# Identity products in a wait, an earlier split of the first shifts, the text residual on VectorE, and another order in the FFN

## What was changed

Before the first scores TensorE executes three 128x128 identity products into the bank of the second scores. The transpose and the split of the first five maxima stand one maximum sooner, on TensorE and VectorE. GpSimd begins to clip the gate weights only after the fifth projection is split. The residual of the text tile is added by VectorE, from PSUM into SBUF, in place of a product with the identity. GpSimd divides the first rstd by 127. In the FFN the orders of VectorE and ScalarE are new, and the rows of tiles 1 and 2 are turned after the third gate/up product of the tile before, not after the second.

```diff
+FIRST_SHIFTS_FILL = 3
@@ tensor, scores
                     if n == 0 and h == 0:
+                        pe.wait_ge(s_q1, 4)
+                        pe.wait_ge(s_r1, 4)
+                        keep_clock(bank[1], FIRST_SHIFTS_FILL)
                         pe.wait_ge(s_pad, 2)
                         pe.wait_ge(s_q1, 5)
                         pe.wait_ge(s_r1, 5)
@@ tensor, the loop over units
                     if r < ALL:
                         rows(r)
+                    if r == GU + 1:
+                        transpose_maxima(0)
...
-                    if r > GU and r % GU == 1 and r < ALL + GU:
+                    if r > 2 * GU and r % GU == 1 and r < ALL + GU:
                         transpose_maxima(r // GU - 1)
...
-                project_rest(1, range(PAIRS - 1))
-                residual(1)
-                project_rest(1, LAST)
+                project_rest(1, range(PAIRS))
...
+                TURN_ROWS = (2, 2)
...
-                        if n == 1 and t < 2:
+                        if t < 2 and n == TURN_ROWS[t]:
                             turn_rows(t + 1)
@@ scalar
-                    A(hc[t], bank[OUTB[1]] if t == 1 else h1[2], ACT.Identity, scale=-1.0, bias=sc[t][:, MEAN:MEAN + 1]).then_inc(s_hc, 1)
+                    A(hc[t], h1[t], ACT.Identity, scale=-1.0, bias=sc[t][:, MEAN:MEAN + 1]).then_inc(s_hc, 1)
...
                 silu(0, 0)
+                silu(0, 1)
                 quantise(1)
-                silu(0, 1)
+                silu(0, 2)
                 rows_out(1)
-                silu(0, 2)
+                silu(0, 3)
                 center(2)
-                silu(0, 3)
-                keep_rows(1)
+                silu(1, 0)
                 quantise(2)
-                silu(1, 0)
-                keep_rows(2)
-                rows_out(2)
                 silu(1, 1)
                 silu(1, 2)
+                rows_out(2)
                 round_hidden(0)
...
                 hidden_out(1)
+                keep_rows(2)
                 round_hidden(2)
@@ gpsimd
                 round_up(2)
+                pool.wait_ge(s_q3, 5)
                 for r in range(PIECES):
                     clip_weights(0, r)
...
                 second_rstd(0)
+                pool.wait_ge(s_frs, 1)
+                g.tensor_scalar(sc[0][:, RSD:RSD + 1], sc[0][:, RS:RS + 1], 1.0 / 127.0, None, ALU.mult).then_inc(s_frd, 1)
@@ vector
                 for r in range(ALL + 2):
+                    if r == GU + 1:
+                        shifts(0)
                     if r < ALL:
                         maximum(r)
...
+                def add_residual(t):
+
+                    dve.wait_ge(s_po, t + 1)
+                    if t == 1:
+                        dve.wait_ge(s_rb, 3)
+                    else:
+                        dve.wait_ge(s_dup, 16)
+                    step(tt(h1[t], bank[OUTB[t]], TX[:] if t == 1 else H0[:, 1, :], ALU.add))
...
-                    step(ts(s(SX), s(AM), s(RS), 1.0 / 127.0, ALU.mult, ALU.mult))
-                    step.settle()
-                    step(ts(s(SX), s(SX), LN_EPS, None, ALU.add))
+                    step(ts(s(SX), s(AM), s(RSD), LN_EPS, ALU.mult, ALU.add))
...
                 row_maximum(0)
-                center(1)
                 first_row_scale()
                 clip_rows(0)
                 first_rows_out()
+                add_residual(1)
+                center(1)
                 row_maximum(1)
                 multiply(0, 0)
+                part_maximum(0, 0, 0, 1)
+                multiply(0, 1)
                 clip_rows(1)
-                multiply(0, 1)
+                add_residual(2)
+                multiply(0, 2)
                 center(2)
-                multiply(0, 2)
+                multiply(0, 3)
                 row_maximum(2)
-                multiply(0, 3)
-                part_maximum(0, 0, 0, 2)
+                multiply(1, 0)
+                part_maximum(0, 1, 1, 3)
                 clip_rows(2)
-                multiply(1, 0)
-                part_maximum(0, 1, 2, 4)
-                hidden_maximum(0, 2)
                 multiply(1, 1)
+                part_maximum(0, 2, 3, 4)
+                hidden_maximum(0, 3)
+                multiply(1, 2)
                 part_maximum(1, 0, 0, 2)
-                multiply(1, 2)
```

More of the change, by code:

```diff
@@ L235, in program @@
         MEAN, VAR, VE, RS, AM, SX, IX, SXG, SXU, AM2, SHS, IH, SHD, UNREAD, AMP = range(15)
+        RSD = 18
         SPARE = 19
@@ L288, in program @@
         s_h1, s_xq, s_xt, s_xe = sem("second_norm_rows"), sem("rows_quantised"), sem("quantised_transposed"), [sem("first_quantised_copied"), sem("quantised_copied")]
-        s_fve, s_frs = sem("second_variances_offset"), sem("second_rstds")
+        s_fve, s_frs, s_frd = sem("second_variances_offset"), sem("second_rstds"), sem("first_rstd_of_127")
         s_rm, s_sx, s_hm, s_sd2 = sem("row_maxima"), sem("hidden_factors"), sem("hidden_maxima"), sem("down_factors")
@@ L629, in project_out, with residual @@
                     return mm(bank[OUTB[t]], a, wo[:, pair, :], start=(pair == 0), stop=(pair == PAIRS - 1))
-                def residual(t):
+                def residual():
                     pe.wait_ge(s_rb, 3)
-                    mm(bank[OUTB[t]], ident, (H0[:, 0, :], TX[:])[t], start=False, stop=False)
+                    mm(bank[OUTB[0]], ident, H0[:, 0, :], start=False, stop=False)
                 at = weighted_at()
@@ L682, in _ @@
                     if n == RESIDUAL_UNIT:
-                        residual(0)
+                        residual()
                 def project_rest(t, pairs):
@@ L1017, in keep_rows @@
                         act.wait_ge(s_xr, 1)
-                    if t < 2:
-                        nc.scalar.copy(h1[t], bank[OUTB[t]]).then_inc(s_hs, 1)
+                    if t == 0:
+                        nc.scalar.copy(h1[0], bank[OUTB[0]]).then_inc(s_hs, 1)
                     else:
@@ L1411, in _ @@
                         down_abs_part(ABS_BY_ACT + ABS_BY_DVE.index(r))
-                    if r > GU and r % GU == 1:
+                    if r > 2 * GU and r % GU == 1:
                         shifts(r // GU - 1)
@@ L1428, in center @@
                 def center(t):
[L1430 to L1436, removed]
+                    rows = bank[OUTB[0]] if t == 0 else h1[t]
+                    if t == 0:
+                        dve.wait_ge(s_po, 1)
+                    else:
                         step.settle()
@@ L1459, in first_row_scale @@
                     s = lambda k: sc[0][:, k:k + 1]
-                    dve.wait_ge(s_frs, 1)
+                    dve.wait_ge(s_frd, 1)
                     step.settle()
-                    step(ts(s(SX), s(AM), s(RS), 1.0 / 127.0, ALU.mult, ALU.mult))
-                    step.settle()
-                    step(ts(s(SX), s(SX), LN_EPS, None, ALU.add))
+                    step(ts(s(SX), s(AM), s(RSD), LN_EPS, ALU.mult, ALU.add))
                     step.settle()
@@ L1529, in finish @@
                     dve.wait_ge(s_dn, t + 1)
-                    dve.wait_ge(s_hs, (1, 2, 4)[t])
+                    dve.wait_ge(s_hs, (1, 1, 3)[t])
                     if t < 2:
```

## The program it belongs to

```python
h = tok_ref(log_dt, B, inv_A_real, A_imag, x, 512)    # (8, 192, 512), a state space kernel
h = concatenate([h, txt], axis=1)                     # 192 state rows, 128 text rows
h = h + attn_ref(layernorm(h), Wq, Wk, Wv, Wo, bo)    # 32 query heads of 16, 8 key heads, softmax
h = h + ffn_ref(layernorm(h), w_gate, w_up, w_down)   # 512 -> 2048 -> 512

def quant_weight(w): scale = mean(abs(w)) + 1e-5; return clip(round(w / scale), -1, 1), scale
def quant_act(x):    s = max(abs(x), axis=-1) / 127 + 1e-5; return clip(round(x / s), -128, 127), s
def qlinear(x, w):   xq @ wq.T * s * scale
def ffn_ref(x, ...): return qlinear(silu(qlinear(x, w_gate)) * qlinear(x, w_up), w_down)
```

## Baseline

| what | value |
|---|---|
| time of the profiled execution, and span of its slowest core | 181.07 us, 178.9 us |
| PE, DVE, ACT, POOL busy | 134.5, 125.0, 120.9, 81.2 us |
| mean granted clock of cores 0 to 7 | 0.952, 1.000, 0.990, 0.952, 0.990, 0.952, 1.000, 0.952 |
| spans of cores 0 to 7 | 178.9, 176.9, 178.8, 177.8, 178.3, 178.7, 177.0, 178.5 us |
| granted clock of core 0 in 66 to 76, 76 to 80, 80 to 84, 84 to 88 us | 1.00, 0.74, 0.83, 1.00 |
| one maximum over two blocks (L1375) | 816 ns mean |
| the spread product of eight matmuls (L503) at 79.48 and at 81.82 us | 1.92 and 1.05 us |
| first gate/up product begins; VectorE idle before its first multiplication | 144.16 us; 2.27 us |
| matmuls busy in 144 to 152, 152 to 160, 160 to 172 us | 7.91, 7.25, 11.60 us |

### Profiler output for the unedited kernel

How to read it: one execution, slowest core, us unless ns; L and a number is a source line. 1 busy time by engine, 2 the same in 40 slices (tenths; PEclk the granted TensorE clock), 3 DMA queues, 4 the chain that set the end, 5 groups by cost and what they waited for, 6 DMA issues and landing times.

```text
span 178.8 us, 3614 instructions; the slowest of 8 cores (176.9 to 178.9 us)
## 1 busy us (share of the span) xinstructions
PE 134.5 (75%) x1400; PEld 77.3 (43%) x1400; DVE 125.0 (70%) x257; ACT 120.9 (68%) x236; POOL 81.2 (45%) x80
## 2 busy tenths in 40 slices
PE   0002100686898979789999998999998999899992
PEld 0002100576787957458334433434334434345542
DVE  1799999999374367995799979742004847889661
ACT  2899999999486266666775765775664146776540
POOL 2002059999963400897408967996000432322000
PEclk9999999999999999969999999999999999999999
DMA  5999999500099999442125100000000000000012
GB/s 135 243 310 313 350 324 352 198 7 4 4 293 281 319 317 268 88 110 68 44 62 239 29 7 3 0 1 5 0 0 0 0 4 0 0 0 0 4 59 88
DMA packets 7488, 20.24 MB, mean 113 GB/s; under 512 B 1136, under 2 KB 4464, under 8 KB 5680
## 3 DMA queue, kind: packets, MB, share of 16 engines
q1 hardware_dynamic: 7392, 19.95, 36.6%
q10 hardware_dynamic: 80, 0.07, 0.1%
HBM read 17.22 MB, written 0.66 MB: 100 GB/s over the span
## 4 chain that ended last, share of the span: by engine, by line
PE 51%; DVE 26%; ACT 6%; issue 6%; POOL 5%; DMA 3%; SPq 0%; DVEq 0%; POOLq 0%; ACTq 0%
PE banks L629 6%; PE banks L573 6%; PE banks L595 5%; PE banks L539 5%; DVE work L301 4%; POOL work L1110 4%; PE banks L598 3%; PE banks L725 3%; PE banks L746 3%; DMA quantised_weights<-params 2%; PE banks L472 2%; PE banks L577 2%; PE banks L729 2%; PE banks L503 2%; DVE maxima L1375 2%
## 5 line engine op out<-in xcount | busy, mean ns | idle before, releaser
L1375 DVE TENSOR_REDUCE maxima<-banks 128x2 f32<-128x640 f32 x40 | 32.3, 816 | 7.9 <-PE banks L539 7.6
L1132 POOL TENSOR_SCALAR quantised_weights<-quantised_weights 128x2048 bf16<-128x2048 int16 x12 | 22.6, 1912 | 0.0
L970 ACT ACTIVATE raw_weights<-banks 128x320 f32<-128x320 f32 x40 | 16.0, 438 | 9.3 <-PE banks L573 5.6
L970 ACT ACTIVATE work<-banks 128x320 f32<-128x320 f32 x40 | 16.8, 440 | 7.4 <-PE banks L573 5.1
L841 ACT ACTIVATE quantised_weights<-raw_weights 128x2048 bf16<-128x2048 f32 x8 | 15.2, 1906 | 0.8 <-DMA raw_weights<-w_up 0.8
L455 PE MATMUL banks<-work 128*32 128x16 f32 x576 | 11.7, 214 | 4.7 <-POOL work L1104 1.6
L1122 POOL TENSOR_SCALAR quantised_weights<-raw_weights,inverse_weight_scales 128x2048 int16<-128x2048 f32 x4 | 7.9, 1976 | 16.1 <-PE banks L517 10.8
L725 PE MATMUL banks<-quantised_weights,raw_weights 128*128 128x512 bf16 x64 | 14.6, 379 | 0.6 <-DVE work L1487 0.5
L434 PE MATMUL banks<-constants 128*128 128x128 f32 x8 | 2.0, 438 | 16.7 <-DVE moments L1247 16.7
L301 DVE TENSOR_TENSOR work<-work,banks 128x768 f32<-128x768 f32 x16 | 14.0, 937 | 0.0
L573 PE MATMUL banks<-work 98*128 98x320 bf16 x48 | 13.4, 303 | 0.5 <-ACT raw_weights L970 0.3
(11 more groups left out here) (247 smaller groups left out, 331.1 us busy)
## 6 DMA issues: line engine op xcount, KB each, us to landing
raw_weights<-w_gate SPq DMA_DIRECT2D x4, 1024.0 KB, 13.6
raw_weights<-w_up SPq DMA_DIRECT2D x4, 1024.0 KB, 23.8
raw_weights<-w_down SPq DMA_DIRECT2D x4, 1024.0 KB, 15.4
work<-work SPq DMA_DIRECT2D x18, 80.0 KB, 6.6
attention_weights<-wq SPq DMA_DIRECT2D x1, 1024.0 KB, 19.2
attention_weights<-wo SPq DMA_DIRECT2D x1, 1024.0 KB, 7.7
quantised_weights<-spreads SPq DMA_DIRECT2D x1, 720.0 KB, 9.2
out<-raw_weights SPq DMA_DIRECT2D x2, 256.0 KB, 2.0
```

The costliest lines, as they stand in the source:

```text
L970: A(dst, bank[h][:, 0:SEQ], ACT.Exp).then_inc(s_e, 1)
L1132: g.tensor_scalar(q_piece[m][r], q_piece[m][r].bitcast(I16), 1.0, -1.0, ALU.min, ALU.max).then_inc(s_w2, 1)
L1375: v.reduce_max(mx[:, 2 * r:2 * r + 2], ps[:, k:k + 2, 0:SEQ], axis=AX.X).then_inc(s_mr, 1)
```

## Forecast, written ahead of the run

A chain through several engines was taken to end the waits of a TensorE otherwise close to full. Gains of 0.6 + 0.5 + 0.5 + 0.9 + 0.5 = 3.0 us, less 0.2, gave 178.3 us, range 176.7 to 179.9.

## Timing with the edit

The kernel now needs 1.3% less time.

The changed kernel takes 179.36 us against 181.32 us for the kernel before, medians of 20 executions each. The ratio is 0.9872, with a 95% interval of 0.9845 to 0.9899. That is 2.3 us of 181.3 at the ratio, or 1.8 to 2.8 us at its ends. The ratios here leave out disturbed executions: those with one die over 1% longer at a lower clock, and those over 1.5% above the fastest of the same kernel.

The account below looks back on a forecast made before the run.

Parts of the forecast that it names:

- the earlier split: First shifts: moving the split ahead of one 0.82 us maximum brings the shift rows' landing forward by about 0.6 us.
- the new FFN order: FFN: SiLU of tile 1 no longer stands behind a quantisation that waited 0.95 us; 0.5 us counted.
- the clock: First shifts: three identity products partly fill TensorE's idle time, after which the clock falls; 0.5 us, half the loss.
- GpSimd's clips beside VectorE's subtraction: First shifts: GpSimd's new wait returns about 1.05 us of VectorE time, half on the path; 0.5 us in the sum.
- The start of gate/up: FFN: text tile's residual product and the statistics leave the road to the first gate product; gate/up starts 0.9 us sooner.
- a fuller VectorE: Deduction of 0.2 us from the summed gain; VectorE gets one added sum of about 0.7 us in the FFN.

Follow-up runs that it names:

- The FFN part alone: Kernel before with only the text residual, the rstd over 127 and the FFN's new orders, attention part unchanged: 181.02 us, ratio 0.9967.

## Looking back

### Why the prediction was right, and which of its steps failed

The forecast was 178.3 us (range 176.7 to 179.9), a gain of 2.8 us, with a chance of 0.90 for faster; 179.36 us and a ratio of 0.9872 came out, a gain of 2.3 us. Direction and range held. That the sum came so close is in part luck: terms that were too large (the earlier split, the new FFN order) made up for one that was too small (the clock).

**The main cause is TensorE's clock, kept by the three identity products.** Before, TensorE stood idle 1.3 us for the first shift rows (the maxima that the queries carry as two extra rows, brought by DMA), and on six of eight cores the granted clock was 0.50 for some microseconds soon after (core 0, 78 to 80 us). The 40 us from the first score product to the last maximum took 41.4 to 42.0 us on those cores and 40.3 to 40.4 us on the two that kept it. With the three products alone added to the kernel before, all eight cores of the profiled execution took 40.3 to 40.4 us, and the kernel's ratio was 0.9925 (0.9883 to 0.9967), 1.4 us where the whole change gave 2.3. With the whole change less the products, five of eight cores lost the clock again and took 41.4 to 41.6 us where the others took 40.0. By each core's mean clock, over many executions of each kernel, 229 of 312 cores have the loss in the kernels without the products and 15 of 272 in those with them. The granted clock 0.50 is the lower of the two levels, 1.2 against 2.4 GHz. The Trainium skill, TensorE: Matmul & The Clock Gate, What's actually happening, says that the clock gate has these two states only and follows how busy the engine was; the trace of core 0 agrees: 1.00, a stretch of 0.50, then 1.00. Other traces also have a value between the two: with the change less the products, core 3 shows 0.81 from 63 to 66 us, and there the measurement decides. The prediction allowed 0.5 us, half of the loss it saw, "since other cores show other drops". That was the mis-sized term: 1.0 to 1.6 us on a core that loses the clock, 1.4 us in the time with the products alone. The metric is the slowest of eight cores, so a loss that six of them have counts in full; the table of core clocks had that in it, since the two cores without the drop had spans of 176.9 and 177.0 us and the others 177.8 to 178.9.

**The earlier split: 0.6 us forecast, at most 0.4 us found and none in the time.** The split of the first five maxima did start 0.6 us sooner after the first maximum (7.41 against 8.04 us), but the first score product stayed at 11.24 against 11.26 us, the mean of the cores. Two things took it. When the rows are in time, as in the profiled executions of three other kernels with the early split (without the products, without GpSimd's wait, with a shorter maximum in the FFN: 10.84 to 11.12 us), the next wait ends only 0.1 to 0.4 us sooner than before: it is for the remainder of the fifth projection on VectorE, behind three maxima. And the two transfers landed too late for that on seven of eight cores of the changed kernel: the first score product came 3.56 to 4.74 us after the split, where 3.44 is what the VectorE work allows and 3.2 was the time before. With the split put back and all else of the change kept, the kernel took 178.93 us, ratio 0.9848 (0.9812 to 0.9883), no longer than with it. Why the transfers were late in some executions is not settled. Core 2, where it took 4.74 us, had its DMA engines at 1.10 of busy share in 72 to 73 us, while core 1, at 0.10, took 3.56; but without GpSimd's wait core 0, at 1.05, had the score product at 3.44 us.

**GpSimd's clips beside VectorE's subtraction: right mechanism, 0.5 us forecast, 0.35 us found with the late split and 0.8 us with the early one.** The subtraction fell from 1.53 to 0.47 us, and without the new wait it took 1.42 us again. With the clock kept, the wait took the stretch from the first score product to the last maximum from 40.35 to 40.0 us where the split was late. Inside the full change, taking the wait out made it 40.8 instead of 40.0 us, which cancels what the earlier split had given. The Trainium skill, SBUF — State Buffer, SBUF: two separate sides, says that VectorE, with two inputs in SBUF, and GpSimd take a shared pair of ports by an exclusive lock, held for a whole instruction. The trace without the wait agrees: the clip that began at 74.93 was over at 76.82, and the subtraction that began at 75.74 ended 0.34 us behind it, at 77.16.

**The start of gate/up: 0.9 us forecast, 1.0 us found.** From the last maximum to the first gate/up load it took 24.6 instead of 25.7 us, on every core. The residual product of the text tile (1.02 us, 0.86 on the chain of waits) was on the path, and the sum that replaces it on VectorE (0.68 us) runs beside the gate/up products. How the 1.0 us divides between this product and the statistics that no longer stand ahead of the first row scale, no run shows.

**The FFN order: 0.5 us forecast, less 0.2 us for a fuller VectorE; 0.7 us came, and 0.9 us was given back.** Tiles 0 and 1 took 15.25 instead of 15.92 us. Tile 2's gate/up products then took 5.12 instead of 4.20 us, since TensorE arrived before the chain that it needs. That chain runs from the row scale of tile 2 on GpSimd, for which ScalarE's quantisation waits 1.15 us ahead of a SiLU, over multiplication, maximum, hidden scale and rounding to the last multiplication of tile 1. In the changed kernel the chain of waits runs outside TensorE from 149.59 to 160.92 us. With one 0.67 us maximum taken out of it (the last quarter of tile 0's hidden row, so the result is no longer the same), tile 2's stretch shrank to 4.40 us. The wait of the quantisation was moved from one SiLU to the next, not removed: that is what the term of 0.5 us overlooked. The FFN part alone measured 0.9967 (0.9937 to 0.9998), 0.6 us, and 0.8 us in the traces, against 1.2 us forecast.

Put together: 1.4 us for the products, 0.35 for GpSimd's wait, 0.6 to 0.8 for the FFN and 0 for the split make 2.35 to 2.55 us, against the 2.3 us measured (1.8 to 2.8). But the parts do not simply add. The whole change less the products had a ratio of 0.9882 (0.9845 to 0.992), 2.1 us, where GpSimd's wait and the FFN alone make 1.0 to 1.2 us; so by the times the products are worth 1.4 us as the only edit and 0.2 us, not resolved, as the last one. The traces show one reason. From the first to the last maximum the slowest core took 52.6 us without the products, where it lost the clock and its rows were in time, and 52.1 us with them, where it kept the clock and its rows were 1.3 us late. How often rows come late in the unprofiled executions is not known.

### What to carry to other kernels

Where the slowest of several cores is the metric, count a clock loss in full if most cores show it, unless something else holds the slowest core, and read its price as the difference between cores of one run that kept the clock and cores that lost it: here 1.0 to 1.6 us, for 0.83 us of filler inside a wait. Before moving an operation ahead, look for the second wait behind the one it shortens; here it ended at most 0.4 us sooner. And a wait moved from one instruction to the next in an engine's list is not a wait removed: follow the other engines' chain to the place where TensorE meets it again.

### What was not expected of the hardware

The same program lost the clock on some cores and not on others with the same idle time: before the change, core 1 waited 1.35 us and kept it, core 0 waited 1.34 us and lost it. Three 128x128 identity products, 0.83 us in a gap of about 1.5 us, were enough to keep it on all eight profiled cores and, by the mean clock, on 257 of 272 cores over all executions counted. Behind the same three products the clock fell with 2.36 us and with 1.40 us of waiting and stayed with 1.44 us. With two transfers of 2.5 KB the first score product came 3.2 us after the split on every core before, and 3.56 to 4.74 us after it on seven of eight cores when they were issued 0.6 us sooner; the eighth, at 3.44 us, did not wait for them.
